# A fused decoder kernel on 8 cores: in one causal attention layer the diagonal tiles are masked on VectorE after the exponential, rounds stand one step further apart, and a few filler matmuls move

**Trace summary.** One profiled execution on the slowest core, in us unless ns is written; L12 is line 12 of the kernel. 1 busy time (PEld: TensorE's weight loads), 2 busy tenths in 40 slices (PEclk: granted clock), 3 DMA queues, 4 the chain that ended last, 5 costly groups with the idle time before them and its releaser, 6 DMA issues.

```text
span 321.2 us, 4673 instructions; the slowest of 8 cores (317.1 to 321.2 us)
## 1 busy us (share of the span) xinstructions
PE 289.6 (90%) x1759; PEld 173.1 (54%) x1759; DVE 161.4 (50%) x344; ACT 153.4 (48%) x292; POOL 63.3 (20%) x113
## 2 busy tenths in 40 slices
PE   6798999999997888999999899988988899898987
PEld 2456987745535433343435578833453465456785
DVE  0555655175677478655621297157342217522452
ACT  1524654457543481655555455446752455423422
POOL 1600065932669911212110000000000000000000
PEclk9879999999999999999999999999999999999899
DMA  6997000000000014000000370000000000000000
GB/s 147 306 336 277 2 2 2 1 0 2 0 0 0 1 35 123 25 2 3 0 2 2 117 299 2 1 0 2 1 0 2 0 0 2 0 2 0 0 3 8
DMA packets 3222, 13.71 MB, mean 43 GB/s; under 512 B 768, under 2 KB 1280, under 8 KB 2816
## 3 DMA queue, kind: packets, MB, share of 16 engines
q1 hardware_dynamic: 3200, 13.42, 12.9%
HBM read 12.96 MB, written 0.46 MB: 42 GB/s over the span
## 4 chain that ended last, share of the span: by engine, by line
PE 58%; DVE 17%; ACT 10%; issue 7%; POOL 3%; DMA 3%; SPq 1%; DVEq 0%; ACTq 0%; POOLq 0%
PE psum L850 5%; PE psum L218 4%; PE psum L786 4%; PE psum L1029 3%; DMA w_sb<-in_weights 3%; POOL big L1152 3%; PE psum L1529 3%; PE psum L230 3%; PE psum L799 2%; PE psum L1485 2%; PE psum L1495 2%; DVE negmax L1606 2%; PE psum L2262 2%; ACT squares L243 2%; PE psum L829 2%
## 5 line engine op out<-in xcount | busy, mean ns | idle before, releaser
L218 PE MATMUL psum<-ident 128*128 128x512 bf16 x190 | 51.2, 384 | 0.0
L1606 DVE TENSOR_REDUCE negmax<-psum 128x2 f32<-128x1024 f32 (+3 forms) x32 | 25.3, 820 | 15.9 <-PE psum L1474 15.9
L1029 PE MATMUL psum<-x_pad,w_sb 128*128 128x512 f32 x64 | 29.3, 598 | 0.5 <-DVE big L1101 0.5
L218 PEld LDWEIGHTS psum<-ident 128*128 128x128 bf16 x190 | 18.6, 100 | 16.2 <-issue 2.0
L850 PE MATMUL psum<-vals,probT 128*128 128x27 f32 (+7 forms) x148 | 20.4, 276 | 0.0
L896 DVE TENSOR_REDUCE smax<-psum 128x4 f32<-128x308 f32 x28 | 13.2, 473 | 14.3 <-PE psum L786 14.3
L786 PE MATMUL psum<-kheads,qT 128*128 128x308 f32 (+1 forms) x72 | 19.1, 384 | 0.4
L850 PEld LDWEIGHTS psum<-vals,probT 128*128 128x128 f32 (+1 forms) x148 | 18.4, 191 | 1.9 <-issue 1.8
L1029 PEld LDWEIGHTS psum<-x_pad,w_sb 128*128 128x128 f32 x64 | 11.4, 190 | 13.2 <-issue 8.6
L1152 POOL TENSOR_TENSOR big<-big 128x512 f32<-128x512 f32 x10 | 14.4, 1455 | 17.8 <-DVE big L1128 17.8
L868 ACT ACTIVATE probT<-psum 128x640 f32<-128x640 f32 (+1 forms) x18 | 10.9, 608 | 14.5 <-PE psum L799 14.4
(11 more groups left out here) (385 smaller groups left out, 567.4 us busy)
## 6 DMA issues: line engine op xcount, KB each, us to landing
w_sb<-in_weights SPq DMA_DIRECT2D x1, 3264.0 KB, 12.4
w_sb<-in_weights SPq DMA_DIRECT2D x1, 2048.0 KB, 17.7
w_sb<-in_weights SPq DMA_DIRECT2D x1, 1104.0 KB, 21.1
w_sb<-in_weights SPq DMA_DIRECT2D x1, 896.0 KB, 10.2
w_sb<-in_weights SPq DMA_DIRECT2D x1, 832.0 KB, 22.9
w_sb<-in_weights SPq DMA_DIRECT2D x1, 720.0 KB, 23.9
w_sb<-in_weights SPq DMA_DIRECT2D x1, 704.0 KB, 12.2
ints_sb<-in_ints SPq DMA_DIRECT2D x1, 512.0 KB, 12.3
```

The lines of the kernel that those rows point to most:

```text
L218: nc.tensor.matmul(bank[b].rearrange("p (n c) -> p n c", n=4), ident16[:, :], ident16[:, :].unsqueeze(1).broadcast_to([P, 4, P]), start=Tr ...
L1029: nc.tensor.matmul(bank[n], w("l0f_w1", 512 * e + P * blk, 512 * e + P * blk + P), x_all, start=True, stop=True)\
L1606: ins = nc.vector.tensor_reduce(negmax2[n % 2][:, i, :], round_banks("max", step)[:, :, at:at + l1a_len(i)], X, ALU.max, negate=True)
```

**Starting point.**

| what | us |
|---|---|
| time, median of 3 runs | 322.47 |
| the profiled execution: time, and span of its slowest core (core 3) | 322.97, 321.2 |
| PE busy, DVE busy, ACT busy, POOL busy in the span | 289.6, 161.4, 153.4, 63.3 |
| first stacks made (L1343, 12 matmuls) | 117.17 to 119.92 |
| first scores (L1469), first exponential's input ready (L1495) | 119.92, 130.08 |
| last product with the values (L1529) ends | 172.72 |
| branch of this layer's output: transposes L1547, then L318, L320, L318, L320 | 174.97 to 177.23 |
| granted TensorE clock, mean over the cores | 0.984 to 0.995 |

**Computes.**

```python
q = _gelu(q_r).reshape(b, s, 16, 8).transpose(0, 2, 1, 3)      # after rotation
k = _gelu(k_r).reshape(b, s, 16, 8).transpose(0, 2, 1, 3)
v = (ckv @ wv + bv).reshape(b, s, 16, 8).transpose(0, 2, 1, 3)
scores = jnp.einsum('bhqd,bhkd->bhqk', q, k) * scale
causal = jnp.triu(jnp.ones((s, s), dtype=bool), k=1)
scores = jnp.where(causal[None, None], -jnp.inf, scores)
attn = jax.nn.softmax(scores, axis=-1)
out = jnp.einsum('bhqk,bhkd->bhqd', attn, v)
x = _layernorm(x + (out.transpose(0, 2, 1, 3).reshape(b, s, E) @ wo + bo))
```

**Patch.** The diagonal tiles of the turned rounds are no longer masked by a matmul. DVE sets their forbidden entries to zero after the exponential, with one operation a round (minimum with 3e38, times a 0/1 mask that POOL copies once); its operand is 128 x 256, or 128 x 512 in rounds of two strips. The product with the values waits for it. The turned round comes six steps after the max round (five for the first three). The maxima are turned at other steps (4, 8, 11, ...). Of the stacks all but the first are copied by ACT, and the fourth is made after the first scores. The result of the first two groups of heads is copied a step later, transposed a step after that in its own bank; the last groups are copied by DVE. Filler matmuls are added at eight steps in place of three, at steps 26 and 27 and ahead of the end. In four places (this layer, the next two attentions and one cross-attention) the matmul of the branch by the centring matrix is issued ahead of a wait, in place of a filler or beside fewer.

```diff
@@ -1157,6 +1157,8 @@
 def self_out_pe(pe, before, divided, streams, out_name):
+    for st in streams:
+        nc.tensor.matmul(st.acc, centre, st.x, start=True, stop=False)
     pe.wait_ge(sig("self_divided"), before["divided"] + divided)
@@ -1166,7 +1168,8 @@
         pe.wait_ge(sig("self_joined"), before["joined"] + s + 1)
-        branch_pe(pe, st, [(centred_w(out_name), joined[:, 0, st.col:st.col + st.width])])
+        nc.tensor.matmul(st.acc, centred_w(out_name), joined[:, 0, st.col:st.col + st.width], start=False, stop=True)\
+            .then_inc(sig("branch_" + st.name), 1)
@@ -1188,8 +1191,10 @@
+TURNED_STRIPS = [[(3, 0)], [(0, 0), (2, P)], [(1, 0)]]
 ROUNDS = 3 * PAIRS
-LAG, WEIGHTED_LAG = 5, 2
+LAG, WEIGHTED_LAG = 6, 2
@@ -1198,10 +1203,17 @@
+def turned_step(r):
+    return r + LAG - 1 if r < 3 else r + LAG
+MAX_STEPS = {4 if n == 0 else 3 * n + 5: n for n in range(PAIRS)}
+TURNED_AT = {turned_step(r): r for r in range(ROUNDS)}
 L1A_ORDER = []
-for r in range(ROUNDS + LAG):
-    L1A_ORDER += [("max", r)] if r < ROUNDS else []
-    L1A_ORDER += [("turned", r - LAG)] if r >= LAG else []
+for step in range(ROUNDS + LAG):
+    L1A_ORDER += [("max", step)] if step < ROUNDS else []
+    L1A_ORDER += [("turned", TURNED_AT[step])] if step in TURNED_AT else []
@@ -1219,7 +1231,7 @@
-    return 3 * (2 * (m // 3) + 1) + m % 3 + LAG + WEIGHTED_LAG
+    return turned_step(3 * (2 * (m // 3) + 1) + m % 3) + (WEIGHTED_LAG if m // 3 < PAIRS // 2 - 1 else 1)
@@ -1231,7 +1243,14 @@
 def by_token_bank(n):
-    return bank[7 if n < PAIRS // 2 - 1 else n - (PAIRS // 2 - 1)]
+    return bank[6 if n < 2 else 7 if n < PAIRS // 2 - 1 else n - (PAIRS // 2 - 1)]
+def copies_at(step):
+    return [n for n in range(len(L1A_BATCHES)) if n in batches_at(step - 1 if n < 2 else step)]
+def tokens_at(step):
+    return [n for n in range(len(L1A_BATCHES)) if n in batches_at(step - 3 if n < 2 else step - 2)]
@@ -1256,6 +1275,20 @@
+shown = probT[0][:, 0:2 * P]
+def l1a_cut_own(eng, r):
+    n, x = r // 3, r % 3
+    tiles = len(STRIPS[x])
+    own = l1a_exp(n, x)[:, :, 0:P * tiles]
+    if r == 0:
+        eng.wait_ge(sig("l1a_constants"), L1A_CONSTANTS + 1)
+    eng.wait_ge(sig("self_exp"), r + 1)
+    eng.scalar_tensor_tensor(own, own, 3.0e38, shown[:, 0:P * tiles].unsqueeze(1).broadcast_to([P, 2, P * tiles]),
+                             ALU.min, ALU.mult).then_inc(sig("l1a_own_cut"), 1)
@@ -1288,6 +1321,8 @@
+LATE_WARM = (26, 27)
+WARM_AT = (1, 2, 3, 5, 6, 7, 9, 10)
 STACK_STEPS = {1: 4, 3: 5, 5: 6, 7: 7}
@@ -1330,7 +1365,7 @@
 def stack_copier(n):
-    return "act" if n % 2 else "dve"
+    return "act" if n else "dve"
@@ -1421,31 +1456,43 @@
     pe.wait_ge(sig("consts"), 2)
-    for n in range(4):
+    for n in range(3):
         l1a_stack_pe(pe, n)
     for step in range(weighted_step(3 * PAIRS // 2 - 1) + 3):
+        for n in tokens_at(step):
+            l1a_by_token_pe(pe, n)
+        if step in MAX_STEPS:
+            l1a_max_pe(pe, MAX_STEPS[step], step)
+        if step < ROUNDS:
+            l1a_scores_pe(pe, step)
+        if step == 0:
+            l1a_stack_pe(pe, 3)
         if step in STACK_STEPS:
             n = STACK_STEPS[step]
-            pe.wait_ge(sig("l1a_stacked_" + stack_copier(n - 1 if n > 4 else 2)), (n + 1) // 2 if n > 4 else 2)
+            pe.wait_ge(sig("l1a_stacked_act"), n - 1 if n > 4 else 2)
             l1a_stack_pe(pe, n)
-        for n in batches_at(step - 2):
-            l1a_by_token_pe(pe, n)
-        if step % 3 == 1 and step >= 4 and (step - 4) // 3 < PAIRS:
-            l1a_max_pe(pe, (step - 4) // 3)
-        if step < ROUNDS:
-            l1a_scores_pe(pe, step)
-        if 1 <= step <= 3:
-            pe.wait_ge(sig("l1a_stacked_act"), 2)
+        if step in LATE_WARM:
+            pe.wait_ge(sig("l1a_slots_kept"), PAIRS // 2 - 1)
+            keep_clock_up(pe, 2, 6)
+        if step in WARM_AT:
+            if step < LAG - 1:
+                pe.wait_ge(sig("l1a_stacked_act"), 3)
+            else:
+                pe.wait_ge(sig("l1a_max_kept"), len([m for m in MAX_STEPS if m <= step]))
             keep_clock_up(pe, 1, 7)
-        if 0 <= step - LAG < ROUNDS:
-            l1a_turned_pe(pe, step - LAG)
+        if step in TURNED_AT:
+            l1a_turned_pe(pe, TURNED_AT[step])
         for m in range(3 * PAIRS // 2):
                 l1a_weighted_pe(pe, m)
+                if m == 3 * PAIRS // 2 - 1:
+                    keep_clock_up(pe, 2, 4)
+    for s in (0, 1):
+        pe.wait_ge(sig("l1a_slots_kept"), len(L1A_BATCHES) - 1 + s)
+        nc.tensor.matmul(batch[s].acc, centre, batch[s].x, start=True, stop=False)
     for n, s in enumerate((0, 1)):
         l1a_out_pe(pe, s, n)
-        keep_clock_up(pe, WARM_STEP // 2, spare_bank(3))
     for n, s in enumerate((0, 1)):
@@ -1458,8 +1505,8 @@
     if n < BY_SELECT:
-        pe.wait_ge(sig("l1a_stacked_dve"), n + 1)
-        pe.wait_ge(sig("l1a_stacked_act"), n + 1)
+        pe.wait_ge(sig("l1a_stacked_dve"), 1)
+        pe.wait_ge(sig("l1a_stacked_act"), 2 * n + 1)
     else:
@@ -1478,16 +1525,12 @@
     round_free_pe(pe, "turned", r)
-    banks, strips = round_banks("turned", r), STRIPS[r % 3]
+    banks, strips = round_banks("turned", r), TURNED_STRIPS[r % 3]
     for i, at in strips:
                              stacks[1][half_rows(b), n, P * k:T], start=at == 0, stop=False, skip_group_check=True)
-    for b in range(2):
-        own = banks[:, b, :].rearrange("p (t q) -> p t q", t=NT)[:, 0:3 * len(strips) - 2:3]
-        nc.tensor.matmul(own, hidden16[:, :], ident16[:, :].unsqueeze(1).broadcast_to([P, len(strips), P]),
-                         start=False, stop=False, skip_group_check=True)
     if r % 3 == 0:
@@ -1496,16 +1539,13 @@
-def l1a_max_pe(pe, n):
+def l1a_max_pe(pe, n, step):
     if n == 0:
-        pe.wait_ge(sig("l1a_stacked_act"), 2)
+        pe.wait_ge(sig("l1a_stacked_act"), 3)
     else:
         pe.wait_ge(sig("l1a_max_kept"), n)
-        done = [m for m in range(len(L1A_BATCHES)) if weighted_step(L1A_BATCHES[m][2] - 1) + 2 <= 3 * n + 4]
-        if done:
-            pe.wait_ge(sig("self_divided"), len(done))
     for i in range(NT):
@@ -1514,15 +1554,15 @@
         pe.wait_ge(sig("self_v_kept"), 1)
-        pe.wait_ge(sig("l1a_stacked_act"), BY_SELECT)
-        pe.wait_ge(sig("l1a_stacked_dve"), BY_SELECT)
+        pe.wait_ge(sig("l1a_stacked_act"), 2 * BY_SELECT - 1)
     if x == 0 and g:
         pe.wait_ge(sig("l1a_slots_kept"), g)
+        pe.wait_ge(sig("self_divided"), min(g, 2))
     if x == 0 and g == PAIRS // 2 - 1:
         pe.wait_ge(sig("l1a_max_kept"), PAIRS)
-    pe.wait_ge(sig("self_exp"), 3 * (2 * g + 1) + x + 1)
-    for i, at in STRIPS[x]:
+    pe.wait_ge(sig("l1a_own_cut"), 3 * (2 * g + 1) + x + 1)
+    for i, at in TURNED_STRIPS[x]:
         k = NT - 1 - i
@@ -1534,8 +1574,8 @@
     pe.wait_ge(sig("l1a_slots_kept"), n + 1)
-    if n < PAIRS // 2 - 1:
-        pe.wait_ge(sig("l1a_max_kept"), 2 * g + 4)
+    if n == 2:
+        pe.wait_ge(sig("l1a_max_kept"), PAIRS)
     for t in tiles:
@@ -1544,46 +1584,51 @@
     for i in range(2):
-        mm = nc.tensor.transpose(batch[s].var[:, P * i:P * i + P], narrow_out[:, 2 * s + i, :], ident)
+        mm = nc.tensor.transpose(bank[2 + s][:, P * i:P * i + P], narrow_out[:, 2 * s + i, :], ident)
     mm.then_inc(sig("self_outT"), 1)
     pe.wait_ge(sig("self_joined"), n + 1)
-    branch_pe(pe, st, [(centred_w("l1a_o"), joined[:, 0, st.col:st.col + W])])
+    nc.tensor.matmul(st.acc, centred_w("l1a_o"), joined[:, 0, st.col:st.col + W], start=False, stop=True)\
+        .then_inc(sig("branch_" + st.name), 1)
     act.wait_ge(sig("self_outT"), n + 1)
-    nc.scalar.activation(joined[:, 0, st.col:st.col + W], st.var, ACT.Copy).then_inc(sig("self_joined"), 1)
+    nc.scalar.activation(joined[:, 0, st.col:st.col + W], bank[2 + s][:, 0:W], ACT.Copy).then_inc(sig("self_joined"), 1)
+def l1a_result_keep(eng, copy, n):
+    g, tiles, weighted = L1A_BATCHES[n]
+    cols = slice(P * tiles[0], P * tiles[-1] + P)
+    eng.wait_ge(sig("self_weighted"), weighted)
+    if g >= 2:
+        eng.wait_ge(sig("l1a_by_token"), g - 1)
+    copy(wide_out[:, g % 2, cols], bank[7 if n == PAIRS // 2 - 1 else 6][:, cols]).then_inc(sig("l1a_slots_kept"), 1)
     l1a_prep_act(act)
-    for n in (1, 3):
+    for n in (1, 2, 3):
         l1a_stack_keep(act, act_copy, n)
     for step in range(weighted_step(3 * PAIRS // 2 - 1) + 1):
-        if step in STACK_STEPS and STACK_STEPS[step] % 2:
+        if step in STACK_STEPS:
             l1a_stack_keep(act, act_copy, STACK_STEPS[step])
-        if step % 3 == 1 and step >= 4 and (step - 4) // 3 < PAIRS:
-            n = (step - 4) // 3
+        if step in MAX_STEPS:
+            n = MAX_STEPS[step]
             act.wait_ge(sig("l1a_max_turned"), n + 1)
             nc.scalar.activation(max_rows(n)[0:PARTS_AT, :], bank[7][0:PARTS_AT, :], ACT.Copy).then_inc(sig("l1a_max_kept"), 1)
-        r = step - LAG
-        if 0 <= r < ROUNDS:
```

(41 more changed lines are left out.)

**Forecast.** The prediction took TensorE to set the pace once rounds run, with DVE level after the change. Gains of 2.5, 1.7, 0.7 and 1.6 us sum to 6.5 us, from 322.5 to 316.0 us, range 312.5 to 320.5 us.

**Effect.** New time over old: 0.9894, so faster.

The changed kernel takes 318.99 us (median of 4 runs, 317.40 to 320.26), the kernel before, timed beside it, 322.27 us. The ratio is 0.9894 with a 95% interval of 0.9845 to 0.9942: faster by 1.1%, or 3.3 us, where 6.5 us were forecast. Some executions, before the change too, run several per cent longer, with a lower granted clock on several cores, and the ratios leave such executions out.

The account below looks back on a forecast made before the run.

Parts of the forecast that it names:

- the fill, up to the first product with the values: While the first rounds fill: DVE loses two stack copies of about 0.68 us each, one stack leaves the way; 1.7 us gained.
- the stretch that TensorE bounds: Middle of the changed attention: masking matmuls leave TensorE's chain; half of 0.76 us over five or six periods, 2.5 us gained.
- the end of the stage: Result in its own bank waits less for the maxima, while last products wait for a cut and fillers are added; 0.7 us gained.
- centring matmuls issued early, in four places: Hoisted centring matmuls cost 0.70 us on the chain in one place; over four places 1.6 us gained, part of each wait remaining.
- level with TensorE at 5.3 us per three rounds: Changed attention: DVE's maxima (3.3 us), cuts (1.6 us) and divisions reach about 5.3 us per three rounds, as much as TensorE needs.
- the 0.76 us: Masking matmuls taken out of TensorE's chain per three rounds, at 0.22 us a one-strip round and 0.32 us a two-strip one.
- the queueing that the forecast feared: DVE saturates in its fixed order, three rounds take 6.6 us in place of 6.02, some 324 us; slower by over 0.5%: 0.06.

**Why the prediction had the direction right and the size nearly double.**

The kernel became 3.3 us faster (318.99 against 322.27 us); 6.5 us were forecast. On a core whose clock stays up, the parts of the forecast and of the traces stand side by side (us gained):

| part | forecast | measured |
|---|---|---|
| the fill, up to the first product with the values | 1.7 | 1.4 |
| the stretch that TensorE bounds | 2.5 | 1.9 |
| the end of the stage | 0.7 | -1.3 |
| centring matmuls issued early, in four places | 1.6 | 1.7 |
| sum | 6.5 | 3.7 |

**The main cause, as forecast: the mask left TensorE's chain.** In the middle of this attention TensorE sets the pace. Its 48 masking matmuls in the turned rounds (those with the keys on the partitions) stood on the chain at 0.22 and 0.32 us a round. With them put back and the cut on DVE made nearly empty, the kernel took 323.2 us; with the cut as small and the mask still off TensorE, 317.2 us. In the stage itself the two differ by 5.1 us. That is the price of the mask on TensorE.

**What DVE asked for it: 1.1 us in the stage.** The forecast had DVE level with TensorE at 5.3 us per three rounds and therefore counted half of the 0.76 us that the masks took there. Half of it over five or six periods is 1.9 to 2.3 us, so the 2.5 us put down were more than the forecast's own terms give; 1.9 us were measured (two stretches of six steps, 24.1 us before and 22.2 us after). The cuts cost what was put down (0.418 and 0.683 us; forecast 0.44 and 0.71), but DVE was not full: between 135 and 150 us it was busy 11.8 of 15 us on the slowest core, 9.0 us before the change. That is about 4.4 us per three rounds, so the queueing that the forecast feared (6.6 us per three rounds, some 324 us) did not come. Still TensorE waits for it at one place per six steps, where a result is divided: from 140.9 us to the end of that division at 146.0 us DVE works with a single pause of 0.16 us. With the cuts reduced to one column this wait is gone, the period falls from 11.1 to 10.8 us, and the end of the stage gains 0.5 us. The swap of mask for cut is thus worth up to 5.1 - 1.1 = 4.0 us. It is an upper figure, because the hand-over from ACT over DVE to TensorE was there in both runs. The swap alone in the old kernel, where the clock fell on every core, gives 3.2 us by an estimate at full clock.

**The step that failed: "0.7 us gained" at the end of the stage.** The forecast named what would stand there, the last products behind a cut and added fillers, and priced neither by itself: it took a bank of its own for the result and shorter waits for the maxima to outweigh them. From the first product of the third group of heads to the start of the last product of all pass 12.8 us where 11.5 passed: 1.3 us were lost. Two causes are measured, each by itself. The products of the last group come one step behind their rounds, where the others have two, so that exponential and cut of the last rounds stand bare in front of them. With the second step given back the last product starts 1.4 us sooner (52.2 against 53.6 us after the first stack matmul); the kernel took 317.43 us, which the interval does not set apart from 318.99 us. The added fillers, and the waits they stand behind, cost 1.2 us from the first product to the last on cores at full clock, and 0.5 us before it. The two were not taken away together.

**The fill: 1.4 us, forecast 1.7 us, but not by the copies alone.** The forecast put the gain down to stack copies that leave DVE. With those copies moved and the mask on TensorE again the first product came 20.1 us after the first stack matmul, as before (20.0); with the mask off, 18.6 us. With the swap alone, it came after 19.3 to 19.5 us on the cores whose clock stayed up until then. So the gain needs both. For the same reason the worth of the rest of the change depends on what it is added to: with the mask on TensorE it made the stage 1.6 us longer than before, and added to the swap alone it cost about 0.8 us (60.8 against the estimated 60.0 us). The copies, the banks and the sixth step were not measured one by one.

**The early centring matmuls: 1.7 us, forecast 1.6 us over four places.** The centring matmul needs nothing of the step it stood behind, so issued earlier it fills a wait. The three late ones alone made the kernel before 1.3 us shorter on each core and took it to 321.2 us. The fourth, in this attention, brought 0.4 us at most: from the start of the last product to the next layer's first matmul pass 7.2 us (60.8 less 53.6), where 7.6 passed before.

**The sum.** 4.0 for the swap, less 1.6 for the rest of the stage, plus 1.3 for the late layers is 3.7 us on a core that keeps its clock, the same 3.7 us as in the table; the timed 3.3 us are those of the slowest of eight.

**What the forecast did not have: the granted clock.** In the profiled execution of the changed kernel one core fell to 1.2 GHz at the end of the stage and needed 2.5 us more for it than most of the others (63.3 against 60.8 us). It set the time. TensorE had waited 1.02 us there, run for over 1 us, and fell with matmuls under way. With the swap alone, without the added fillers, every core lost clock somewhere in the stage; with the three late centring matmuls alone, which leave this stage as it was, two cores lost it too. The Trainium skill, "TensorE: Matmul & The Clock Gate", section on HAM oscillation, tells of a kernel in which longer waits, for DMA, between groups of matmuls bring the clock down each time. The traces agree in that the fall comes after a wait, and differ in that it comes after 1.02 us and not each time: seven cores with the same waits kept their clock. So the waits make it likely at most. That the added fillers prevent it is a reading of two kernels without them; it isn't proven.

**What to carry to other kernels.**

Where one engine sets the pace, moving even a 0.2 us operation off it can pay for most of its length (here 5.1 of 6.1 us, before the costs). What it costs in return does not show in the other engine's mean load: DVE was busy 11.8 of 15 us, and yet TensorE waited for it at the one place where DVE had worked almost without a pause for some 5 us. Look at the ends of a pipelined stage apart from its middle: a shorter lag there lays bare the latency of every engine between two matmuls. Measure a change of several parts part by part, and each part both alone and on top of the others: here a gain of 1.4 us in the fill appears only when two parts stand together.

**What the runs showed of the hardware that was not expected.**

In the stage that changed, the same program with the same waits kept 2.4 GHz on seven cores and fell to half on the eighth (clock 0.50 between 168 and 172 us), and the time of the kernel is that of the unlucky one. A cut on DVE (`scalar_tensor_tensor`) of 128 columns in each half takes 0.418 us in the changed kernel. Of one column in each half it still takes 0.154 us, as the row of the run with the mask back on TensorE shows:

```profile
L1290 DVE SCALAR_TENSOR_TENSOR big<-big,probT 128x2 f32<-128x2 f32 x12 | 1.8, 154 | 4.0 <-ACT big L1632 4.0
```
